# Sorting each group's edges by relation, and gathering half of layer 3's rows beside the relation table

**Profile.** The page is one execution under the profiler, slowest core; times in us unless marked ns, Lnnn a source line. Parts: engine busy times, 40 slices in busy tenths (PEclk is TensorE's granted clock), DMA queues, the critical chain, the costliest instruction groups (busy, mean ns, idle before and its releaser), DMA issues. The chain is left out here.

```text
span 2174.0 us, 30438 instructions
## 1 busy us (share of the span) xinstructions
PE 1604.2 (74%) x7856; PEld 1334.8 (61%) x7857; DVE 812.8 (37%) x2225; ACT 356.0 (16%) x870; POOL 942.9 (43%) x968
## 2 busy tenths in 40 slices
PE   1777777877569987999996666566566579449994
PEld 1666676766529976888885444344444368338883
DVE  6222222222454665222223243334343477421112
ACT  1000010100032312222221000000000057312221
POOL 3777777777430001110101777777777500121110
PEclk9999999999879998999998688877888889769997
DMA  5334333333210004555553444444433300021103
GB/s 160 116 109 121 113 113 113 112 103 102 67 39 1 0 0 146 206 194 212 197 190 138 124 122 123 122 141 119 124 105 105 97 1 0 25 94 41 41 22 130
DMA packets 113343, 222.22 MB, mean 102 GB/s; under 512 B 23098, under 2 KB 50075, under 8 KB 113110
## 3 DMA queue, kind: packets, MB, share of 16 engines
q0 software_dynamic: 44304, 121.24, 19.0%
q1 hardware_dynamic: 59752, 93.19, 12.1%
q10 hardware_dynamic: 9182, 6.72, 1.1%
HBM read 139.06 MB, written 82.02 MB: 102 GB/s over the span
## 5 line engine op out<-in xcount | busy, mean ns | idle before, releaser
L739 PE MATMUL bank<-hT,sum_onehot 128*128 128x256 f32 x1024 | 331.3, 488 | 221.7 <-DMA hT<-rel_d,idx_slot 123.0
L655 POOL DMA_INDIRECT hT<-rel_d,idx_slot x416 | 403.7, 970 | 206.6 <-issue 117.7
L483 POOL DMA_INDIRECT hT<-xn_d,idx_slot x416 | 405.3, 974 | 161.2 <-issue 123.7
L739 PEld LDWEIGHTS bank<-hT,sum_onehot 128*128 128x128 f32 x1024 | 244.4, 247 | 308.5 <-DVE sum_onehot L682 87.8
L557 PE MATMUL bank<-sum_onehot,hT 128*128 128x128 f32 x2048 | 292.0, 305 | 123.7 <-DMA hT<-xn_d,idx_slot 103.7
L557 PEld LDWEIGHTS bank<-sum_onehot,hT 128*128 128x128 f32 x2048 | 277.0, 217 | 154.2 <-DVE sum_onehot L493 65.9
L227 PE MATMUL bank<-p_w_h,xTh 128*128 128x512 f32 x500 | 197.8, 396 | 5.9 <-POOL p_w_l L1147 5.9
L228 PE MATMUL bank<-p_w_l,xTh 128*128 128x512 f32 x500 | 195.7, 391 | 0.0
L229 PE MATMUL bank<-p_w_h,xTl 128*128 128x512 f32 x500 | 195.5, 391 | 0.0
L1201 DVE COPY hT<-bank 128x512 f32<-128x512 f32 x125 | 86.4, 691 | 235.6 <-PE bank L229 217.7
L691 DVE TENSOR_TENSOR agg<-agg,bank 128x256 f32 x128 | 53.9, 421 | 295.6 <-PE bank L739 199.4
(11 more groups left out here) (278 smaller groups left out, 2148.2 us busy)
## 6 DMA issues: line engine op xcount, KB each, us to landing
rel_d<-hT SPq DMA_DIRECT2D x240, 256.0 KB, 2.0
wd_s<-in_L_ffn_Wd SPq DMA_DIRECT2D x8, 1024.0 KB, 5.7
hT<-xn_d,idx_slot POOLq DMA_INDIRECT x416, 2.7
hT<-rel_d,idx_slot POOLq DMA_INDIRECT x416, 2.8
p_w_raw<-in_L_gnn_weight POOLq DMA_DIRECT2D x18, 256.0 KB, 4.6
sorted_d<-zeros SPq DMA_DIRECT2D x8, 514.0 KB, 3.3
se_rows<-sorted_d SPq DMA_DIRECT2D x8, 514.0 KB, 3.8
xn_d<-p_xn SPq DMA_DIRECT2D x4, 640.0 KB
```

Source lines behind the costliest of these rows:

```text
L483: nc.gpsimd.indirect_dma_start(out=ring[:, s % RING, j, :], out_offset=None, in_=xn_d, in_offset=bass.IndirectOffsetOnAxis(ap=idx_slot[:, ...
L655: nc.gpsimd.indirect_dma_start(out=ring[:, s % RING, j, :], out_offset=None, in_=table, in_offset=bass.IndirectOffsetOnAxis(ap=idx_slot[:, ...
L739: last = nc.tensor.matmul(bank[b][:, 0:D], onehot[:, slot, j, :], ring[:, s % RING, j, :], start=(j == 0), stop=(j == CH - 1))
```

**Old kernel.**

| | before |
|---|---|
| median of 3 runs | 2179.68 us (2173.8 to 2180.5) |
| the profiled execution | 2175.92 us |
| its span | 2174.0 us |
| TensorE / VectorE / ScalarE / GpSimd busy | 1604.2 / 812.8 / 356.0 / 942.9 us |
| granted TensorE clock, mean | 0.885 |
| gathers of layer 1's sum (line 483) | 416, 405.3 us busy |
| gathers of layer 3's sum (line 655) | 416, 403.7 us busy |

**Task.**

```python
x = x + _L0_gnn_ref(_layernorm(x), src, dst, L0_gnn_weight, L0_gnn_bias)      # layer 1
x = x + _L0_ffn_ref(_layernorm(x), ...)                                      # layer 2, top 2 of 8 experts
x = x + _L1_gnn_ref(_layernorm(x), L1_gnn_weight, edge_weight1, src, dst, edge_type_20)   # layer 3
x = x + _L1_ffn_ref(_layernorm(x), ...)                                      # layer 4, 8 experts

def _L0_gnn_ref(x, edge_row, edge_col, weight, bias):
    support = x @ weight
    gathered = jnp.take(support, edge_col, axis=0)
    out = jax.ops.segment_sum(gathered, edge_row, num_segments=N_NODES)
    return out + bias

def _L1_gnn_ref(h, weight, norm, edge_src, edge_dst, rel_type):
    h_all = jnp.einsum('ni,rio->nro', h, weight)
    msg = h_all[edge_src, rel_type] * norm
    agg = jax.ops.segment_sum(msg, edge_dst, num_segments=h.shape[0])
    return jax.nn.relu(agg)
```

**Patch.** Beside layer 1's sum, after each group's step, VectorE does one step of a sorting network over the 512 edges of every group at once (a group to a partition, 104 partitions). Four keys per edge carry relation, place and 16 bits of payload: source row in the table, destination, and the two halves of the weight. In the end a chunk holds the edges of about a quarter of the relations. TensorE turns the sorted edges back, and `pairs_i` holds how many pairs of relations must be stored before a batch of 4 groups' chunk can be gathered.

In the table stage GpSimd no longer splits weights but gathers the first two chunks of all groups (208 gathers, j = 0 of all groups and then j = 1), each batch as soon as its pairs are stored; SyncE stores the batches to `early_d`. ScalarE loads and splits the weights and stores the table, VectorE writes the weights' rests. In layer 3's sum SyncE reads the first two chunks of a group back with one plain DMA, and GpSimd gathers only the other two; the indices are read where they lie, without a copy by ScalarE. The one-hot of a group's first further tile is written ahead of the group's own product being added.

```diff
     idx_slot = sb("idx_slot", [P, RING, CH], I32)
     spans = sb("spans", [1, 3, NG + 1], I32)
+    pairs_i = sb("pairs_i", [1, EARLY * NB], I32)
     bank = [ctx.enter_context(nc.psum_tensor(f"bank{i}", [P, 512], F32)) for i in range(8)]
...
-                for a, m in ((SRC, 0), (DST, 2), (SRCREL, 1)):
+                for a, m in ((SRC, 0), (DST, 2)):
                     nc.scalar.copy(ef[0:NG, a, :], raw[0:NG, m, :]).then_inc(s_cast, 1)
-                for n, (a, to) in enumerate(((SRC, src_i), (DST, dst_f), (EW, ew_f), (SRCREL, srcrel_i))):
+                for n, (a, to) in enumerate(((SRC, src_i), (DST, dst_f))):
                     act.wait_ge(s_t, n + 1)
...
+        SRC, REL, DST, EW = range(4)
+        HALF = 16
+        COMPARES = [(1 << p, 1 << d) for p in range(1, 9) for d in reversed(range(p))] + [(GE, GE // 2), (GE, GE // 4)]
+        LEFT_OPEN = 2
+        PACK, UNPACK = 5, 4
+        SORTED = PACK + 2 * len(COMPARES) + UNPACK
...
+                    if s in (2, 3, 5):
+                        a = (2, 3, 5).index(s)
+                        act.wait_ge(s_edgeT, a + 1)
+                        nc.scalar.copy((srcrel_i[:, :, :], late["dst_sorted"][:, :, :], ew_f[:, :, 0:NG])[a],
+                                       bank[6 + a % 2][:, 0:CH * NG].rearrange("p (j g) -> p j g", j=CH))\
+                            .then_inc(s_edges, 1)
...
+                def pack(n):
+                    key, low = word(1, 0), word(1, 1)
+                    if n == 0:
+                        link(nc.vector.tensor_scalar(key, edge(REL), 9, None, ALU.logical_shift_left))
+                        link(nc.vector.tensor_tensor(key, key, place[0:NG, :], ALU.bitwise_or))
+                        link(nc.vector.tensor_scalar(key, key, HALF, None, ALU.logical_shift_left))
+                    elif n == 1:
+                        link(nc.vector.scalar_tensor_tensor(out=low, in0=edge(SRC), scalar=float(R), in1=edge(REL),
+                                                            op0=ALU.mult, op1=ALU.add))
+                        link(nc.vector.tensor_tensor(word(0, 0), key, low, ALU.bitwise_or))
...
+                        link(nc.vector.tensor_tensor(word(0, 3), key, low, ALU.bitwise_or))
...
+                def compare(n, part):
+                    block, far = COMPARES[n]
+                    if part == 0:
+                        dve.wait_ge(s_compared, 4 * n if n <= len(COMPARES) - LEFT_OPEN else 4 * n - 2)
+                    of, to = (keys[0:NG, (n + i) % 2, :].bitcast(F32) for i in range(2))
+                    if block < GE:
+                        def half(ap, h):
+                            return ap.rearrange("p (m z a h d) -> p m z a h d", z=2, h=2, d=far,
+                                                a=block // (2 * far))[:, :, part, :, h, :]
+                        for h, op in enumerate((ALU.min, ALU.max) if part == 0 else (ALU.max, ALU.min)):
+                            nc.vector.tensor_tensor(half(to, h), half(of, 0), half(of, 1), op).then_inc(s_compared, 1)
+                    else:
+                        def half(ap, h):
+                            return ap.rearrange("p (a h d) -> p a h d", h=2, d=far)[:, :, h, :]
+                        nc.vector.tensor_tensor(half(to, part), half(of, 0), half(of, 1), (ALU.min, ALU.max)[part])\
+                            .then_inc(s_compared, 1)
...
+                    if n == 0:
+                        dve.wait_ge(s_compared, 4 * len(COMPARES) - 2 * LEFT_OPEN)
+                    if n < 2:
+                        link(nc.vector.tensor_scalar(low, word(0, n), (1 << HALF) - 1, None, ALU.bitwise_and))
+                        nc.vector.tensor_copy(in_order[0:NG, n, :], low).then_inc(s_inorder, 1)
+                    elif n == 2:
+                        nc.vector.tensor_scalar(low, word(0, 2), HALF, None, ALU.logical_shift_left)
+                        link(nc.vector.tensor_scalar(word(1, 3), word(0, 3), (1 << HALF) - 1, None, ALU.bitwise_and))
+                        nc.vector.tensor_tensor(in_order[0:NG, 2, :].bitcast(I32), low, word(1, 3), ALU.bitwise_or)\
...
+                        link(nc.vector.tensor_reduce(highest[0:NG, :], word(0, 0).bitcast(F32)
+                                                     .rearrange("p (j e) -> p j e", j=CH), AX.X, ALU.max))
+                        link(nc.vector.tensor_scalar(highest_i[0:NG, :], highest[0:NG, :].bitcast(I32), 26, None,
+                                                     ALU.logical_shift_right))
+                        nc.vector.tensor_scalar(need[0:NG, :], highest_i[0:NG, :], -15.0, None, ALU.add)\
+                            .then_inc(s_inorder, 1)
...
+                def sort_step(n):
+                    if n < PACK:
+                        pack(n)
+                    elif n < SORTED - UNPACK:
+                        compare((n - PACK) // 2, (n - PACK) % 2)
+                    elif n < SORTED:
+                        unpack(n - SORTED + UNPACK)
...
-                for s in range(LAP):
-                    step(0, s, s == 0)
-                with dve.Fori(1, passes) as it:
+                for it in range(SORT_PASSES):
+                    for s in range(LAP):
+                        step(it, s, it == s == 0)
+                        sort_step(it * LAP + s)
+                with dve.Fori(SORT_PASSES, passes) as it:
                     for s in range(LAP):
                         step(it, s, False)
+                dve.wait_ge(s_edgeT, 4)
+                link(nc.vector.tensor_reduce(highest_row[:, :], bank[7][0:1, 0:EARLY * NG]
+                                             .rearrange("a (b n) -> a b n", n=BATCH), AX.X, ALU.max))
+                nc.vector.tensor_copy(pairs_i[:, :], highest_row[:, :])
...
+                def turn_edges(a):
+                    pe.wait_ge(s_inorder, a + 1)
+                    if a == 2:
+                        pe.wait_ge(s_edges, 1)
+                    for j in range(CH):
+                        last = nc.tensor.transpose(bank[6 + a % 2][:, j * NG:(j + 1) * NG],
+                                                   in_order[0:NG, a, j * P:(j + 1) * P], ident[0:NG, 0:NG])
+                    last.then_inc(s_edgeT, 1)
...
-            def _(act):
-                def indices(g, s):
...
+                for g in range(NG):
+                    if g >= RING:
+                        sp.wait_ge(s_sum, g - RING + 1)
+                        sp.wait_ge(s_used, g - RING + 1)
+                    sp.dma_start(ring[:, g % RING, 0:EARLY, :], early_rows[g // BATCH, g % BATCH])\
+                        .then_inc(s_back[g % RING], 16)
+                    if g % 8 == 0 and 0 < g // 8 <= NE:
+                        e = g // 8 - 1
+                        sp.dma_start(late["wd_s"][:, e * K1 * D:(e + 1) * K1 * D].rearrange("p (k d) -> p k d", k=K1),
+                                     wd[e, :, :].rearrange("(k p) d -> p k d", p=P)).then_inc(s_wd, 16)
...
             def _(pool):
-                with pool.Fori(0, passes) as it:
-                    for s in range(LAP):
-                        pool.wait_ge(s_idx, it * LAP + s + 1)
-                        pool.sem_inc(s_pool_turn, 1)
-                        for j in range(CH):
-                            nc.gpsimd.indirect_dma_start(
-                                out=ring[:, s % RING, j, :], out_offset=None, in_=table,
-                                in_offset=bass.IndirectOffsetOnAxis(ap=idx_slot[:, s % RING, j:j + 1], axis=0),
-                            ).then_inc(s_got[s % RING], 16)
+                for g in range(NG):
+                    if g >= RING:
+                        pool.wait_ge(s_sum, g - RING + 1)
+                        pool.wait_ge(s_used, g - RING + 1)
+                    for j in range(EARLY, CH):
+                        nc.gpsimd.indirect_dma_start(
+                            out=ring[:, g % RING, j, :].bitcast(I32), out_offset=None, in_=rel_rows,
+                            in_offset=bass.IndirectOffsetOnAxis(ap=srcrel_i[:, j, g:g + 1], axis=0),
+                        ).then_inc(s_got[g % RING], 16)
...
+                    return dve.value_load(spans[0:1, 2, ds(g, 1)], min_val=0, max_val=NT - 1)
+                def begin_further(g, further):
+                    with dve.If(further > 0):
+                        weighted(2, iota_next[:, :], g).then_inc(s_hot2, 1)
+                        dve.sem_inc(s_rel2, 1)
+                        nc.vector.nop()
+                    nc.vector.nop()
+                def end_further(g, w, further):
                     with dve.If(further > 0):
...
-                            further_onehot(g, v, n)
+                            with dve.If(i > 0):
+                                further_onehot(g, v, n)
+                                nc.vector.nop()
                             dve.wait_ge(s_sum2, n)
                             add(v, 2).then_inc(s_acc2, 1)
                             dve.wait_ge(s_acc2, n)
```

(164 more changed lines are left out.)

235 lines of the change are left out of this document (110 added, 125 removed).

**Outcome.** The kernel now needs 1.1% more time.

The changed kernel took 2200.43 us (2195.5 to 2206.6, 4 runs), the kernel before 2177.3 us beside it: ratio 1.0109, 95% interval 1.0088 to 1.0129. It is slower by about 1.1%, where 2100 us was forecast. The profiled execution took 2195.5 us with a span of 2193.8 us, 19.8 us more than before.

The account below looks back on a forecast made before the run. Layer 3's sum was taken as bound by GpSimd's gathers (520 of 546 us), with TensorE next. 2180 - 130 (layer 3's sum) + 40 (table) + 12 (first sum) = 2102, say 2100 us; range 2040 to 2160 us.

Parts of the forecast that it names:

- layer 3's sum 130 us shorter: Layer 3's sum: with 208 gathers in place of 416 the stage falls from 546 to 415 us, 130 us saved.
- the table stage 40 longer: Table stage, 348 us: early gathers and stores crowd the DMA engines into its later part, 40 us added.
- layer 1's sum 12 longer: First sum, 530 us: sorting is hidden behind GpSimd's round except for further tiles, 12 us added.
- The way to the other side that the prediction named as the strongest: Table stores queue, TensorE stalls, sum 3 stays at 480 us: 2180 - 66 + 110 + 25 = 2249 us; slower overall 0.10.
- for VectorE's longer round: Layer 3's sum, in the strongest way to a slower kernel: it stays at 480 us, 66 us saved.
- TensorE as the next limit: Layer 3's sum: GpSimd needs 260 us, so TensorE limits with 128 products at 2.7 to 3.2 us, stage 415 us.
- stay just inside this: Layer 3's sum: VectorE's one-hots (1.12 us a group), addition, more loads and branches just fit the 415 us stage.
- hidden: First sum: some 1.4 us of sorting a group fits VectorE's idle time in GpSimd's 5.1 us round, but for further tiles.
- 356 us of DMA work: Table stage: DMA engines' 184 us now, plus 98 us of gathers and 74 us of stores, crowded into the later part.
- ending 375 us into the table: Table stage: GpSimd's 208 early gathers, 260 us, begin about 113 us in and end at about 375 us.

**Why the prediction was wrong.**

It forecast 2100 us: layer 3's sum 130 us shorter, the table stage 40 longer, layer 1's sum 12 longer. Measured by stage: 72.4 shorter (545.1 to 472.7 us), 47.9 longer, 44.3 longer, and 2200 us.

So layer 3's sum gained less than the other two stages lost, 72.4 against 92.2 us, and that made the kernel slower. The way to the other side that the prediction named as the strongest, with layer 3's sum 66 us shorter "for VectorE's longer round", had this stage nearly right; it had the table at 110 us longer and layer 1's sum at 25.

**The main cause, and the largest error (58 us of 100): VectorE takes over as the limit of layer 3's sum, with a round that the change made longer in most groups.** The prediction named TensorE as the next limit once GpSimd had half the gathers, at 2.7 to 3.2 us a product, and put the stage at 415 us; it said of VectorE's loads and branches that they "stay just inside this". That step failed. TensorE had 2.31 us a product in the mean (296.1 us for 128) and 2.0 us in most (8 matmuls, in the lines below). VectorE took 3.2 to 3.5 us from one group's addition to the next, its round, in plain groups: the 80 of 104 groups whose edges stay within one tile of nodes and need one product. (The 24 with a further tile need a second one-hot, product and addition.) Only 0.42 + 1.11 us of this round is in instructions of the profile. Of the rest 0.6 us went when the loop was written out, and 0.9 us when the one-hots of further tiles were written as before, with a branch a group fewer (3.33 us in the median, away from the loop's return, became 2.71 and 2.40); so the loading of the group's numbers and the branches are in it, and what each takes wasn't measured apart. The changed kernel's timeline:

```profile
1518.66 0.42 DVE L815 TENSOR_TENSOR agg<-agg,bank 128x256 f32 x1 [1.75 <-issue]
...
1519.00 1.11 DVE L798 TENSOR_SCALAR sum_onehot<-iota_row,dst_rel,ew_f 128x128 f32<-128x128 f32 x4
...
1520.16 1.99 PE L878 MATMUL bank<-hT,sum_onehot 128*128 128x256 f32 x8 [1.20 <-DVE sum_onehot L798]
...
1522.17 0.42 DVE L815 TENSOR_TENSOR agg<-agg,bank 128x256 f32 x1 [2.06 <-PE bank L878]
```

TensorE waits for the one-hot at 1520.16 and works 1.99 us. VectorE stands idle 1.75 and 2.06 us ahead of its additions though the product that it adds is long there: the addition at 1522.17 is of the group whose product ended at 1518.95, and the product at 1520.16 is the next group's. And once in each pass of 8 groups, where the loop returns:

```profile
1427.56 0.42 DVE L815 TENSOR_TENSOR agg<-agg,bank 128x256 f32 x1 [5.79 <-issue]
...
1429.07 3.78 PE L878 MATMUL bank<-hT,sum_onehot 128*128 128x256 f32 x8 [5.07 <-DVE sum_onehot L798]
1431.76 0.42 DVE L815 TENSOR_TENSOR agg<-agg,bank 128x256 f32 x1 [2.74 <-issue]
```

5.79 us in which VectorE waits for nothing that the profile shows, and TensorE with it (5.07 us). Eleven such gaps of 3.6 to 6.0 us lie in the stage. With VectorE's loop written out, and nothing else changed, the stage fell from 472.7 to 359.8 us and the kernel to 2079.0 us, 4.4% under the kernel before: gathering half of the rows early was worth its price, and the loop gave the gain away. (The loop of the kernel before wasn't written out in any run; there the gathers set the pace: they ran through 537 of the stage's 545 us, with 9 us of pauses.) Of the 113 us by which the stage got shorter about half (57.8 us) went in the two rounds of each pass at the loop's return, and 52.8 us in the other groups behind the first pass.

The mean granted clock of the stage was 0.79 before, 0.85 after and 0.97 with the loop written out. In plain groups away from the return it didn't set the pace: with a product of over 3.4 us, as at 1429.07, where the granted clock was 0.50 (1.2 GHz), the changed kernel's round was 3.35 us (4 groups), and with one of under 2.2 us it was 3.33 us (49 groups). In the groups with a further tile it may have had a part; that wasn't measured apart.

With the one-hots of the further tiles written as before, after the group's addition, the kernel took 2171.8 us, 29 us less, 21.5 of them in this stage. In rounds away from the return, writing them ahead had saved 65.6 us in groups with a further tile and cost 50.5 us in the others; what it lost, in the sum, is 33.7 us at the return, where the idle 5 us are. Whether writing ahead is to blame for these is open: the kernel before has ten of them (5.0 to 5.7 us), where the gathers set the pace and they cost little, and with compares added to layer 1's sum alone and layer 3's code untouched there is none (the stage took 545.1 us with them and 541.8 us without). The Trainium skill's page Runtime: NRT & Kernel Launch, section Instruction fetch mechanics, says that a taken branch to code that isn't held makes the engine fetch it before it goes on. The traces agree: the queue that brings the engines their instructions moved 65 packets over this stage in the changed kernel and 60 in the kernel before, which have the idle times, and 9 with the further tiles as before and 5 with the compares alone, which have none. What decides whether the loop is fetched anew, its length or its place, no run takes apart.

**Layer 1's sum: hidden work was not free.** The prediction's reasoning, that 1.4 us of compares fit into the 5.1 us round of which VectorE is busy 1.4, was right as to VectorE's time and wrong in the step "hidden": it asked whether VectorE had room and not whether its instructions slow GpSimd, whose gathers set the stage's pace. The timeline of the changed kernel in layer 1's sum:

```profile
303.89 0.95 POOL L519 DMA_INDIRECT hT<-xn_d,idx_slot  x1 [0.31 <-issue]
304.05 1.29 DVE L605 TENSOR_TENSOR sum_keys<-sum_keys 104x512 f32<-104x512 f32 x2
...
305.14 1.61 POOL L519 DMA_INDIRECT hT<-xn_d,idx_slot  x1 [0.30 <-issue]
305.26 0.68 DVE L529 TENSOR_TENSOR sum_onehot<-dst_rel,iota_row 128x512 f32<-128x512 f32 x1
...
307.63 1.29 DVE L605 TENSOR_TENSOR sum_keys<-sum_keys 104x512 f32<-104x512 f32 x2
308.31 2.03 POOL L519 DMA_INDIRECT hT<-xn_d,idx_slot  x1 [0.31 <-issue]
308.84 0.68 DVE L529 TENSOR_TENSOR sum_onehot<-dst_rel,iota_row 128x512 f32<-128x512 f32 x1
```

The gather at 303.89 began ahead of the compares and took 0.95 us. Those at 305.14 and 308.31 began under compares with both inputs in SBUF and the one-hot, of the same kind, next in line, and took 1.61 and 2.03 us; both ended 0.8 us after the one-hot. With the compares alone in the old kernel the gathers took 46.7 us more and the stage 46.8 us more. With one input of the compares moved to PSUM the kernel was still 29 us slower than before; with one input of compares and one-hots in PSUM, gathers fell to 957 ns in the mean (974 before) and the kernel to 0.9945 of the time before, with every compare in it. The Trainium skill's page SBUF — State Buffer, section Who interferes with whom, says that a VectorE instruction with two SBUF inputs contends with a GpSimd instruction that reads SBUF. These runs agree, if the gather's read of its indices is that read (a reading of mine, which no run takes apart). The same section's rule that the order of issue decides which of the two is blocked doesn't tell all: 20 gathers begun 0.30 to 0.56 us ahead of a one-hot, under a compare with one SBUF input, were held to 0.82 us behind the one-hot's end too.

**The table stage: right mechanism, term a little small.** 40 us were forecast from 356 us of DMA work in a stage of 348 us, crowded into its later part; it was 47.9. The DMA work itself was less than forecast (0.84 of 400 us, 336 us). While the early gathers ran, 261 us, the DMA engines were busy 0.98 at 361 GB/s, and both copying engines waited for table stores:

```profile
ACT hT L1365 <- DMA rel_d<-hT: 199.9, 73, 9.2
DVE hT L1424 <- DMA rel_d<-hT: 196.1, 72, 9.1
```

```profile
rel_d<-hT ACTq DMA_DIRECT2D x240, 256.0 KB, 5.1
early_d<-p_early_rows SPq DMA_DIRECT2D x52, 512.0 KB, 6.3
```

The last column is from issue to landing: 5.1 us for a table store, 2.0 before. With the gathers put behind the table its matmuls took 348 us again and stores landed in 2.1 us (one execution), so the new division of work among ScalarE, VectorE and GpSimd costs nothing there. GpSimd, which I had ending 375 us into the table, ended at 382 of 397 us and was not what held it.

**What to carry to other kernels.**

When the bounding engine's work is halved, the next limit is found from the time between two like instructions on each engine (here addition to addition), with register loads, branches and loop returns in it, and not from busy times. Before work is laid into another engine's idle time, look at what its instructions do to the engine that sets the stage: here those with two SBUF inputs lengthened GpSimd's gathers, and the same ones with an input in PSUM did not. When a stage waits on a small loop, write the loop out or look for an idle time at its return, which here came and went with code elsewhere. A transfer moved into a stage whose DMA engines are at half share has to be summed over the stretch in which it can run, not over the whole stage.

**What the runs showed of the hardware.**

- A gather that begins while a VectorE instruction with two SBUF inputs runs ends about 0.82 us after that instruction (or after the next such one, when it stands directly behind: 49 of 50 gathers begun under a compare ahead of the one-hot, with the compares alone), in place of 0.95 us after its own start.
- With one input of these instructions in PSUM, 51 of 51 gathers in the same position took 0.95 us.
- A loop of 8 groups on VectorE stood idle 5.0 to 5.7 us once a pass for nothing that the profile shows, with 60 instruction packets over the stage. The same loop, with other code ahead of it in the program, had 5 packets and no such time.
- Writing out a loop of 104 groups on VectorE moved fewer instruction packets over the stage (38) than the loop did (65), and the stage was 113 us shorter.
